# A fused linear-attention and mixture-of-experts kernel: another order of work for its second group of tokens

### What does this kernel compute?

```python
# block 1: linear attention, 16 heads of 32
q, k, v = split(xn @ W_qkv.T); q, k = phi(q), phi(k)          # phi(z) = elu(z) + 1
out = q * cumsum(k * v) / (q * cumsum(k) + 1e-9)              # along the sequence
x = x + layernorm(out @ W_out.T * 32 ** -0.5)

# block 2: a shared expert of 1408 hidden features, and the best 2 of 8 experts of 352
shared = (silu(xn2 @ sh_gate.T) * (xn2 @ sh_up.T)) @ sh_down  # every token
logits = xn2 @ router.T                                       # top 2, softmax
x = x + layernorm(sum of the chosen experts + sigmoid(xn2 @ shared_gate.T) * shared)
```

### Which lines change?

Three things change. The first group no longer works on the input of the second (`x_stats`, `x_norm`, `x_split` and `x_T` leave its list), and `x_T`'s and `x_norm`'s pieces of weight splitting hang on `y_stats` and `out` instead. The second group gets a list of its own, `SECOND`: the routing logits and units 0 to 5 of the shared expert come first, its own input's preparation stands between them, `qkv` 0 follows unit 5, and the four chunks have two units between them where before they had three, with unit 12 alone between `qkv` 3 and `out`. The loop now covers bodies 2 to 5 in two rounds, and bodies 1, 6 and 7 are written out.

```diff
--- before.py
+++ after.py
@@ -78,6 +78,18 @@
          ("sh", 17), "xn2", ("sh", 18), "scatter", ("sh", 19), ("sh", 20), ("sh", 21), "sh_last", "xn2_T", "sh_end", ("sh_out", 1)]
 for p in range(NP):
     ORDER.insert(ORDER.index(("sh", 2 * p)) + 1, ("max", p))
+SECOND = [(1, ["logits", ("sh", 0), "top", ("sh", 1)]), (0, ["x_stats"]), (1, [("sh", 2)]), (0, ["x_norm"]), (1, [("sh", 3)]),
+          (0, ["x_split", "x_T"]),
+          (1, [("sh", 4), ("sh", 5), ("qkv", 0), "prefix", ("sh", 6), "rank", ("sh", 7), ("div", 0), ("qkv", 1),
+               ("sh", 8), ("sh", 9), ("div", 1), ("qkv", 2), ("sh", 10), ("sh", 11), ("div", 2), ("qkv", 3),
+               ("sh", 12), ("sh_out", 0), ("div", 3), "out", ("sh", 13), "y_stats", "x_stats", ("sh", 14), "z", "x_norm",
+               ("sh", 15), "add", "x_split", "x_T", ("sh", 16), "x2_stats", ("sh", 17), "xn2", ("sh", 18), "scatter",
+               ("sh", 19), ("sh", 20), ("sh", 21), "sh_last", "xn2_T", "sh_end", ("sh_out", 1)])]
+for _, items in SECOND:
+    for p in range(NP):
+        if ("sh", 2 * p) in items:
+            items.insert(items.index(("sh", 2 * p)) + 1, ("max", p))
+SECOND = [(n, [item if not isinstance(item, str) else (item, 0) for item in items]) for n, items in SECOND]
 SHARED = ("logits", "top", "prefix", "rank", "scatter", "max")
 
 
@@ -93,8 +105,8 @@
     items = [item if not isinstance(item, str) else (item, 0) for item in ORDER if keep(item)]
     if kind == "first":
         at = items.index(("out", 0))
-        items[at:at + 2] = [("div", KC - 1), ("out", 0), ("x_stats", 0), ("x_norm", 0)]
-        items.insert(items.index(("y_stats", 0)) + 1, ("x_split", 0))
+        items[at:at + 2] = [("div", KC - 1), ("out", 0)]
+        items.remove(("x_T", 0))
         for c in range(KC - 1):
             items.insert(items.index(("qkv", c if divides else c + 1)) + 1, ("div", c))
     if kind == "last":
@@ -383,9 +395,12 @@
         def bodies(fori, body, tail, divides=False):
 
             body(0, 0, 0, of_group("first", divides))
-            with fori(0, (GROUPS - 2) // 2) as m:
-                body(m * 2 + 1, 1, m, of_group("all"))
+            for n, items in SECOND:
+                body(n, n, 0, items)
+            with fori(0, (GROUPS - 4) // 2) as m:
                 body(m * 2 + 2, 0, m + 1, of_group("all"))
+                body(m * 2 + 3, 1, m + 1, of_group("all"))
+            body(GROUPS - 2, 0, STEPS - 1, of_group("all"))
             body(GROUPS - 1, 1, STEPS - 1, of_group("last"))
             tail(GROUPS, 0, STEPS, TAIL_ORDER)
 
@@ -499,10 +514,12 @@
 
 
             body(0, 0, 0, of_group("first"))
-            with sp.Fori(0, (GROUPS - 2) // 2 - 1) as m:
-                body(m * 2 + 1, 1, m, of_group("all"))
+            for n, items in SECOND:
+                body(n, n, 0, items)
+            with sp.Fori(0, (GROUPS - 4) // 2) as m:
                 body(m * 2 + 2, 0, m + 1, of_group("all"))
-            for n in range(GROUPS - 3, GROUPS):
+                body(m * 2 + 3, 1, m + 1, of_group("all"))
+            for n in range(GROUPS - 2, GROUPS):
                 body(n, n % 2, n // 2, of_group("last" if n == GROUPS - 1 else "all"))
             sp.sem_inc(s_rows, 1)
 
@@ -618,7 +635,7 @@
                         pool.wait_ge(s_scat, n * (16 * GT * TOP_K))
                         alone(pool, "pool")
                         pool.sem_inc(s_idxfree, 1)
-                    if name == "x_norm" and isinstance(n, int) and n == 0:
+                    if name == "out" and isinstance(n, int) and n == 0:
                         pool.wait_ge(s_pwa, 1)
                         nc.gpsimd.memset(ones[:], 1.0).then_inc(s_ones, 1)
                     if name == "expert_scales":
@@ -704,7 +721,7 @@
                         for t in range(GT):
                             act.wait_ge(s_y, n * GT + t + 1)
                             nc.scalar.activation(xn[b][:, t, :], banks[t][:], ACT.Copy, scale=y_inv[:]).then_inc(s_yo, 1)
-                    if name == "x_T" and first:
+                    if name == "y_stats" and first:
                         split_shared(5, 2 * KC)
                     if name == "x_split":
                         x_split(n + 1, xn[1 - b])
@@ -927,8 +944,8 @@
                         stats(LN_X, n + 1, x_in[1 - b])
                     if name == "x_norm":
                         normalize(LN_X, n + 1, xn[1 - b], x_in[1 - b], s_xn)
-                        if first:
-                            shared_lows(0, 5)
+                    if name == "out" and first:
+                        shared_lows(0, 5)
                     if name == "add" and first:
                         shared_lows(5, 2 * KC)
                     if name == "y_stats":
@@ -942,7 +959,7 @@
                         dve.wait_ge(s_x2, n * GT + GT)
                         stats(LN_X2, n, x_in[b])
                     if name == "xn2":
-                        if not isinstance(n, int) or n < GROUPS - 1:
+                        if not isinstance(n, int) or 0 < n < GROUPS - 1:
                             dve.wait_ge(s_t1, n * 64 + 64)
                             alone(dve, "dve")
                         normalize(LN_X2, n, xn2_f, x_in[b], s_xn2)
```

### What did one profiled run look like?

How to read it: one execution, slowest core, us unless ns; L and a number is a source line. 1 busy time by engine, 2 the same in 40 slices (tenths; PEclk the granted TensorE clock), 3 DMA queues, 4 the chain that set the end, 5 groups by cost and what they waited for, 6 DMA issues and landing times.

```text
span 1665.7 us, 30225 instructions
## 1 busy us (share of the span) xinstructions
PE 1482.7 (89%) x10115; PEld 940.2 (56%) x10116; DVE 1049.4 (63%) x1885; ACT 576.0 (35%) x971; POOL 577.5 (35%) x532
## 2 busy tenths in 40 slices
PE   3537999998999999999999999979999999998960
PEld 2214666665667666566666666757556665565530
DVE  7898765864775786586576575655355555443347
ACT  3244423432533443442452443324222332111115
POOL 2331323314224234132332321430244444443328
PEclk9867999999999999999999999989999999999985
DMA  8014115027104204302411421344598899998895
GB/s 358 33 26 119 31 44 132 25 50 123 28 31 102 74 18 96 85 22 69 107 31 43 107 59 42 90 130 133 97 178 188 185 179 166 175 178 140 173 271 202
DMA packets 212090, 180.67 MB, mean 108 GB/s; under 512 B 156560, under 2 KB 156560, under 8 KB 210960
## 3 DMA queue, kind: packets, MB, share of 16 engines
q1 hardware_dynamic: 118080, 118.87, 25.6%
q0 software_dynamic: 18928, 41.76, 12.8%
q10 hardware_dynamic: 74976, 18.62, 7.4%
HBM read 91.32 MB, written 53.54 MB: 87 GB/s over the span
## 4 chain that ended last, share of the span: by engine, by line
PE 71%; DVE 19%; issue 4%; DMA 3%; ACT 2%; POOL 1%; SPq 1%; DVEq 0%; ACTq 0%; POOLq 0%
PE bank L1107 16%; PE bank L1109 15%; PE bank L1108 15%; PE bank L1563 8%; PE bank L1564 8%; PE bank L1565 8%; DVE work L913 3%; DMA work<-work 2%; DVE work L895 2%; DVE work L786 2%; DVE expert_w L773 1%; PE bank L1593 1%; DVE bn_st L1534 1%; DVE w_max L813 1%; DVE expert_w L804 1%
## 5 line engine op out<-in xcount | busy, mean ns | idle before, releaser
L1107 PE MATMUL bank<-work,expert_w 128*128 128x256 f16 (+1 forms) x1792 | 535.0, 299 | 37.6 <-DVE expert_w L890 13.7
L1108 PE MATMUL bank<-work,expert_w 128*128 128x256 f16 (+1 forms) x1792 | 534.7, 298 | 0.0
L1109 PE MATMUL bank<-work,expert_w 128*128 128x256 f16 (+1 forms) x1792 | 534.5, 298 | 0.0
L1563 PE MATMUL bank<-expert_w,work 128*128 (+1 forms) x781 | 260.9, 334 | 14.6 <-DMA work<-work 7.9
L1565 PE MATMUL bank<-expert_w,work 128*128 (+1 forms) x781 | 260.5, 334 | 0.0
L1564 PE MATMUL bank<-expert_w,work 128*128 (+1 forms) x781 | 260.5, 333 | 0.0
L1107 PEld LDWEIGHTS bank<-work,expert_w 128*128 128x128 f16 x1792 | 176.7, 99 | 119.4 <-issue 29.6
L1108 PEld LDWEIGHTS bank<-work,expert_w 128*128 128x128 f16 x1792 | 176.7, 99 | 78.7 <-issue 4.1
L1109 PEld LDWEIGHTS bank<-work,expert_w 128*128 128x128 f16 x1792 | 176.7, 99 | 64.3 <-issue 4.2
L1385 POOL DMA_INDIRECT ffn_rows<-work,tok x71 | 121.8, 1716 | 241.2 <-DVE work L1510 209.4
L1107 PE MATMUL bank<-expert_w 128*128 128x512 f16 x352 | 134.0, 381 | 18.7 <-DVE expert_w L804 18.0
(11 more groups left out here) (208 smaller groups left out, 2111.1 us busy)
## 6 DMA issues: line engine op xcount, KB each, us to landing
expert_w<-w_gate_up_in SPq DMA_DIRECT2D x32, 352.0 KB, 3.0
work<-x_in SPq DMA_DIRECT2D x8, 1024.0 KB, 6.4
x_rows<-work SPq DMA_DIRECT2D x8, 1024.0 KB, 4.3
xn_rows<-work SPq DMA_DIRECT2D x8, 1024.0 KB, 8.2
ffn_rows<-expert_w SPq DMA_DIRECT2D x32, 256.0 KB, 2.2
expert_w<-ffn_rows SPq DMA_DIRECT2D x8, 1024.0 KB, 6.9
work<-w_gate_up_in SPq DMA_DIRECT2D x4, 1408.0 KB, 7.4
work<-w_gate_up_in SPq DMA_DIRECT2D x16, 352.0 KB
```

The lines of the kernel that those rows point to most:

```text
L1107: nc.tensor.matmul(bank, left[0], right[0], start=first, stop=False)
L1108: nc.tensor.matmul(bank, left[0], right[1], start=False, stop=False)
L1109: return nc.tensor.matmul(bank, left[1], right[0], start=False, stop=last)
L1563: nc.tensor.matmul(bank, left[0], right[0], start=first, stop=False)
```

### How long did it take before?

| what | value |
|---|---|
| median of 3 runs | 1665.69 us (1658.58 to 1670.36) |
| the profiled execution's own time / its span | 1667.5 us / 1665.7 us |
| TensorE (PE) busy | 1482.7 us, 89% of the span |
| VectorE / ScalarE / GpSimd busy | 1049.4 (63%) / 576.0 (35%) / 577.5 us (35%) |
| mean granted TensorE clock | 0.955 |
| PE busy from 160 to 200 us / from 240 to 340 us | 40.00 of 40 us / 99.73 of 100 us |
| a chunk of `qkv`: 48 matmuls of 512 columns, one each 0.216 us | 10.4 us |
| a unit of `sh`: 24 matmuls of 256 columns, one each 0.109 us, and 6 of 512 | 3.9 us |
| PE's longest waits from 145 to 285 us | 11.5 us for a DMA transpose (ended at 146), 1.4 us for VectorE |
| PE's longest wait from 285 to 440 us | 5.2 us, put down to "issue", at the end of the loop's first round |

### Faster or slower?

Slower: a run takes 1.3% more time than it did.

| | before | after |
|---|---|---|
| median | 1665.63 us (4 runs, 1658.58 to 1670.36) | 1685.62 us (4 runs, 1684.01 to 1692.16) |
| ratio to before | | 1.0129, 95% interval 1.0094 to 1.0164 |
| the profiled execution's span | 1665.7 us | 1682.3 us |

A forecast was written before the change was run, and what follows sets the result against it. The prediction took TensorE, busy all the time in the second group from 146 us on, as the bound. 1666 + 10.4 - 1 + 3 + 11 + 5 - 5 = 1689 us, taken as 1687 since units may hide part, range 1673 to 1701.

The forecast's parts named there:

- The first chunk's 10.4 us of matmuls move from the gap into the full stretch: Second group's first chunk, done at 124 to 135 us while TensorE otherwise waits, moves behind 146 us: 10.4 us more.
- The logits start about 1 us sooner: At the gap's end, removing VectorE's 6 us on the next input brings the second group's logits about 1 us sooner.
- The input's transposes land about 3 us after unit 5: Second group, input prepared between units 0 and 3: its transposes land about 3 us after unit 5, a new wait.
- The last chunk's chain takes 13 us, one unit covers 3.9 us of it: 9 us of idle and about 2 us of lower clock: Ahead of the second group's projection, one unit instead of four covers the chain: 9 us idle plus about 2 us half clock.
- Behind the projection about 5 us more: Second group: VectorE also gets the next input's statistics and normalisation (2.5 and 3.8 us), delaying hidden rows: about 5 us more.
- One round of the loop fewer saves about one wait of 5 us: At the loop over groups, one round fewer saves about one wait of 5 us.

### Why it was slower, and where the prediction was right or wrong

The kernel became 1.3% slower, 1685.6 against 1665.6 us. The main cause is the order of work in the second group: too few of the shared expert's units stand behind the later attention chunks to cover what these chunks still need on VectorE, GpSimd and ScalarE. The kernel before had 13 units there, three behind each of the first three chunks and four behind the last; now six come ahead of the first chunk, and the chunks have two, two, two and one. One unit, 3.9 us, is left for the last chunk, whose chain takes 16.5 us; TensorE waits 12.4 us for its quotient (the attention's division), and 4.2 us more for VectorE behind the projection, and runs at the lower clock for a while after the quotient's wait and the longer of the others (1.5 and 1.7 us lost). With the first chunk put back to its place of before, and set against the kernel before with the new loop, this order alone made the second group 19.7 us longer (215.1 against 195.4 us); 12.0 us of that was the wait for the quotient and 4.8 us the waits behind it, where the next input's statistics and normalisation stand as well. In that run all 13 units lay behind the first chunk again, eight of them ahead of the second, and the wait at the projection was hardly shorter. So that wait goes with the five units that the last three chunks have, and not with the six ahead of the first chunk by themselves. Dealing the same seven units out otherwise, one behind each of the first three chunks and four behind the last, took the wait at the projection away and put one of 9.6 us ahead of it, and the second group stayed as long (223.5 us). The second cause is the moved chunk: it had filled a gap ahead of 146 us in which TensorE otherwise waits; its place is worth 8.5 us in the second group. A loop with one jump less gives 5.4 us back at the jumps.

Point by point:

- **The first chunk's 10.4 us of matmuls move from the gap into the full stretch.** The mechanism was right, the size wrong: a chunk has three banks of 4 x 3 products, 36 matmuls of 0.216 us, 7.8 us, and not the 48 that the prediction and the table ahead of it counted. The row that it rested on said 36. The chunk, the 2.4 us wait for its transposes and the earlier start together came to 8.5 us when the chunk was put back.
- **The logits start about 1 us sooner.** They started at 144.55 against 146.38 us; 0.4 us of the 1.8 is the earlier start of the whole execution.
- **The input's transposes land about 3 us after unit 5.** TensorE waited 2.4 us for them.
- **The last chunk's chain takes 13 us, one unit covers 3.9 us of it: 9 us of idle and about 2 us of lower clock.** Idle 12.4 us, and the projection took 11.85 us instead of 10.4, so 1.5 us for the clock. The chain was under-sized by 3.5 us. The rows that it rested on begin at VectorE's product with the chunk's third bank, and not at the chunk's last matmul. From that product on it took 13.0 us, as predicted; but VectorE came to it only 3.3 us after the last matmul had ended, as ScalarE had taken the chunk up late, behind the quotient of the chunk before, and its readings with a table load of 1.28 us stand ahead of it. The kernel before already took 15.2 us from the last matmul of this chunk on. Moving the third chunk's division behind the fourth chunk's products took the late start away, but the wait grew to 14.9 us, as VectorE then had both divisions behind it.
- **Behind the projection about 5 us more.** 4.2 us of waits, and 1.7 us at the lower clock after the longer of them. With the next input's statistics and normalisation put ahead of the projection these waits were gone.
- **One round of the loop fewer saves about one wait of 5 us.** 5.4 us: the extra time at jumps was 7.3 and 5.0 us before and 6.9 us once after. But the new loop in the old order saved nothing up to the last chunk (725.4 against 725.6 us from the third group's first chunk on), since 5.5 us came back behind waits for a piece of weights. The whole kernel was 0.4% faster with it (1664.05 us), which these stretches don't explain. A saved wait counts only where nothing else is late behind it.

The errors partly cancel: the moved chunk was 2.6 us and the transposes' wait 0.6 us too large, the idle and the clock 2.9 us and the stretch behind the projection 0.9 us too small. That the forecast of 1687 us lies 1.4 us off is in part luck, the more as the routed experts' stretch varies by 6 us from one execution to the next.

What isn't settled: whether another order with six units first could cover the chains (with one unit between the chunks, and with the projection three units later, the waits only moved, the second time at a cost of 9.7 us up to the last chunk), and why SyncE's fetch of the next input comes later against the group's first chunk in some of the orders. With the new loop in the old order, 2.5 us later, SyncE had waited 6.7 us for a DMA ahead of that fetch, where it had been 3.9 us in the kernel before; what made that DMA late is not shown.

By the Trainium skill ("ScalarE: Activation LUTs", What ACT_TABLE_LOAD costs), a load takes about 1283 ns, and a switch of tables some 2.66 us with its drain. The trace agrees with the first (1.28 us each). It differs from the second: from the end of one ScalarE instruction at 226.72 + 0.68 us to the start of the next with the new table at 228.71 us it takes 1.31 us. This load is part of the last chunk's chain.

### What carries over to other kernels?

Work that another engine's chain can hide behind is a stock: count how many units each chain needs and hand them out, before moving any forward. A chain through engines that also serve the units must be counted with what these engines owe to the neighbours; and it must be counted from the last matmul: read from the middle, at VectorE's product, it came out too short (13 us against 16.5). The same chunk's chain in the kernel before would have shown 15.2 us. And a wait that is taken away in front of a stage shows as a gain only if the stage behind has slack: here moving the projection by three units removed 12.4 us of waiting and brought 21.1 us of others.

### What did the runs show of the hardware?

- After a wait of 2.4 us TensorE's matmuls went on at full clock (granted 1.00 from 160 to 180 us). After one of 3.6 us matmuls of 512 columns took 0.63 us instead of 0.38 from the third on, and the clock was back at 277.5 us, 3.7 us after the restart (1.7 us lost). After 12.4 us the first seven matmuls started 0.43 us apart instead of 0.216, which is the lower level, 1.2 GHz, and cost 1.5 us.
- A jump back of a loop whose body has some 1,800 matmuls cost 5.0 to 7.5 us each time on TensorE's side, over the eight kernels; where no jump lay between two groups in the same order and nothing was late, it took 72.9 to 73.0 us from chunk to chunk in every one of them.
- A fetch of 352 KB issued 2.1 us behind one of 1 MB, with two stores of 256 KB between them, landed after 6.5 us in the kernel before, 6.7 us in the changed one and 7.9 us with the loop alone changed, where the profile's page gives a median of 3.0 to 3.1 us for such fetches.
